# A two-layer graph kernel: loop unrolled into one stage order, first layer norm deferred, adjacency loaded in both layouts

**Trace summary.** One profiled execution on the slowest core, in us unless ns is written; L12 is line 12 of the kernel. 1 busy time (PEld: TensorE's weight loads), 2 busy tenths in 40 slices (PEclk: granted clock), 3 DMA queues, 4 the chain that ended last, 5 costly groups with the idle time before them and its releaser, 6 DMA issues.

```text
span 428.2 us, 6512 instructions
## 1 busy us (share of the span) xinstructions
PE 399.0 (93%) x2015; PEld 345.9 (81%) x2015; DVE 247.9 (58%) x846; ACT 188.1 (44%) x494; POOL 133.5 (31%) x140
## 2 busy tenths in 40 slices
PE   4999999999999999997999999979999999999760
PEld 3779887759888898995888999967898999977760
DVE  5775263453235856682276666651557666828994
ACT  1633322244225545446235446462255555435754
POOL 1122202005521432355313253255113322740451
PEclk9999999998999999998999999998999999999986
DMA  6400101001100010223000102220000000010011
GB/s 222 143 2 1 51 0 50 2 2 47 51 0 2 0 53 0 75 73 101 0 0 0 50 0 73 73 90 11 0 0 0 1 24 24 2 51 0 2 50 49
DMA packets 15509, 14.71 MB, mean 34 GB/s; under 512 B 1380, under 2 KB 10852, under 8 KB 15480
## 3 DMA queue, kind: packets, MB, share of 16 engines
q1 hardware_dynamic: 15192, 14.33, 10.7%
q10 hardware_dynamic: 288, 0.07, 0.1%
HBM read 10.20 MB, written 4.19 MB: 34 GB/s over the span
## 4 chain that ended last, share of the span: by engine, by line
PE 83%; DVE 8%; issue 3%; ACT 2%; DMA 2%; POOL 1%; SPq 1%; DVEq 0%; ACTq 0%; POOLq 0%
PE left L248 13%; PE left L249 13%; PE left L250 13%; PE right_pair L248 8%; PE right_pair L249 8%; PE right_pair L250 8%; PE wide L248 3%; PE wide L249 3%; PE wide L250 3%; DVE res L767 2%; DMA x_in<-in_x 2%; PE tail L250 1%; PE tail L249 1%; PE tail L248 1%; PE turn L958 1%
## 5 line engine op out<-in xcount | busy, mean ns | idle before, releaser
L515 POOL TENSOR_TENSOR adapt<-adapt 128x256 f32<-128x256 f32 x28 | 20.8, 742 | 88.6 <-ACT adapt L439 88.3
L693 DVE TENSOR_TENSOR Z<-right_pair,x_in 128x128 f32<-128x128 f32 x64 | 18.6, 290 | 51.2 <-ACT Z L398 51.2
L492 POOL TENSOR_TENSOR y0T_lo<-xt_in,y0T_hi 128x512 fp32r<-128x512 f32 x16 | 21.0, 1310 | 76.7 <-ACT y0T_hi L383 76.7
L396 ACT ACTIVATE Z_hi<-right_pair 128x128 fp32r<-128x128 f32 x64 | 17.4, 272 | 50.9 <-PE right_pair L250 50.9
L485 POOL TENSOR_TENSOR x_lo<-x_in,x_hi 128x512 fp32r<-128x512 f32 x16 | 20.7, 1291 | 56.3 <-ACT x_hi L375 56.3
L409 ACT ACTIVATE sd<-mv,eps_c 128x4 f32<-128x4 f32 x32 | 9.5, 297 | 58.1 <-DVE mv L714 58.1
L248 PE MATMUL left<-Z_hi,A3T_hi 128*128 128x512 f32 x64 | 26.6, 416 | 4.6 <-DVE Z L702 4.6
L439 ACT ACTIVATE adapt<-tail,a 128x256 f32<-128x256 f32 x56 | 23.4, 468 | 13.5 <-PE tail L250 13.5
L702 DVE TENSOR_TENSOR Z<-left,Z 128x512 f32<-128x512 f32 x16 | 10.9, 690 | 31.5 <-PE left L250 25.4
L415 ACT ACTIVATE outb<-res,nb,r 128x128 f32<-128x128 f32 x64 | 26.0, 482 | 5.9 <-DVE nb L730 5.9
L767 DVE SCALAR_TENSOR_TENSOR res<-wide,s,res 128x256 f32<-128x256 f32 x56 | 27.1, 484 | 2.0
(11 more groups left out here) (215 smaller groups left out, 1185.9 us busy)
## 6 DMA issues: line engine op xcount, KB each, us to landing
x_in<-in_x SPq DMA_DIRECT2D x16, 256.0 KB, 2.8
xt_in<-in_xT SPq DMA_DIRECT2D x16, 256.0 KB, 3.3
out<-outb SPq DMA_DIRECT2D x16, 256.0 KB, 2.5
x<-in_adj SPq DMA_DIRECT2D x4, 256.0 KB, 4.1
wp<-in_W SPq DMA_DIRECT2D x1, 192.0 KB, 4.8
wp_more<-in_W SPq DMA_DIRECT2D x1, 128.0 KB, 4.9
wp<-in_W SPq DMA_DIRECT2D x1, 128.0 KB, 6.3
bias_out<-in_bout SPq DMA_DIRECT2D x1, 128.0 KB, 6.1
```

What stands on the lines that cost most here:

```text
L396: nc.scalar.activation(Z2[0][:, t, b * D:(b + 1) * D], bank[:, 2 * D:3 * D], ACT.Copy)
L492: nc.gpsimd.tensor_tensor(yT[0][1][:, b % 2, :], xt_in[:, b, :], f32(yT[0][0][:, b % 2, :]), ALU.subtract).then_inc(xts_low, 1)
L515: nc.gpsimd.tensor_tensor(parts[:, 0, :, :], parts[:, 0, :, :], parts[:, 1, :, :], ALU.add).then_inc(adapt_sum, 1)
L693: v.tensor_tensor(Z0[:, t, b, :], bank[:, 0:D], x_in[:, b, t * D:(t + 1) * D], ALU.add).then_inc(inner_base, 1)
```

**Old kernel.**

| | before |
|---|---|
| time, median of three | 430.89 us |
| time, lowest and highest | 429.96 and 430.94 us |
| span of the profiled execution | 428.2 us |
| TensorE (PE) busy | 399.0 us, 93% |
| VectorE (DVE) busy | 247.9 us, 58% |
| ScalarE (ACT) busy | 188.1 us, 44% |
| GpSimd (POOL) busy | 133.5 us, 31% |
| chain that ended last | PE 83%, DVE 8%, issue 3%, ACT 2%, DMA 2% |

**Computes.**

```python
# x: (16, 512, 128), adj: (512, 512), all float32
def L0(x, adj, alpha, w, d, fc_w, fc_b):              # 8 linear Euler steps
    h = einsum('bnd,ed->bne', x, fc_w) + fc_b
    alph = sigmoid(alpha)[:, None]
    w_eff = w * clip(d, 0, 1) @ w.T
    for _ in range(8):
        ax = einsum('nm,bmd->bnd', adj, h)
        h = h + (alph * 0.5 * (ax - h) + h @ w_eff - h + x) / 8
    return h

def L1(x, adj, node_vec1, node_vec2, W, b):
    adaptive = softmax(relu(node_vec1 @ node_vec2), axis=1)
    outputs = [x]
    for m in (adj, adj, adaptive):                    # scale by row sums, order 2
        x1 = x * sum(m, axis=1)[None, :, None]
        outputs += [x1, x1 * sum(m, axis=1)[None, :, None]]
    return concatenate(outputs, axis=2) @ W + b

x = layernorm(x + L0(x, adj, ...))                    # LN1, eps 1e-5
out = layernorm(x + L1(x, adj, ...))                  # LN2, eps 1e-5
```

**Patch.** The hardware loop is gone: all groups are written out, and every engine, the DMA queue too, follows one list ORDER. The adjacency comes from the host in two tiled layouts, plain and transposed; the 16 transposes on TensorE are gone, and the gate is applied to the transposed one by a row that a matmul with ones spreads to all partitions. The identity and C are centered, so that R and O2 give rows with mean zero; the x that was added behind R is folded into R. W and the output bias are centered too. O2's sum h is transposed without LN1: LN2 does not change under a row's scale, so LN1's deviation multiplies only the bias and the epsilon of LN2. Statistics are a Square on ScalarE and a sum on VectorE instead of the batch-norm instructions. The next batch's y1 and y2 lie between the four inner products of a batch, and the next group's y1 stands ahead of the last inner product and so ahead of O1.

```diff
-        def run(engine, stages):
-            for stage in FIRST:
-                ...
-            with engine.Fori(1, G) as g:
-                for stage in STEADY:
-                    if stage[0] in stages:
-                        stages[stage[0]](g, *stage[1:])
-            for stage in LAST:
-                ...
+        ORDER = FIRST + [stage for g in range(1, G) for stage in steady(g)] + LAST
+        def run(stages):
+            for stage in ORDER:
+                if stage[0] in stages:
+                    stages[stage[0]](*stage[1:])
...
-        STEADY = [("sqrt",), ("splitx", 0), ("O1", 0), ("O1", 1), ("O1", 2), ("O1", 3), ("y1", 0),
-                  ("y2", 0), ("O2", 0), ("splitxT", 0), ("stat1", 0), ("O2", 1), ("stat1", 1),
-                  ("norm1", 0), ("splitx", 1), ("scale1", 0), ("O2", 2), ("stat1", 2), ("R", 0, 0),
...
+                *([("y1", n)] if g == 1 else []), ("O1", p, 0), ("O1", p, 1), ("O1", p, 2), ("O1", p, 3),
+                ("y2", n), *more[0], ("O2", p, 0), ("O2", p, 1), ("sq1", p, 0), ("T", p, 0), ("ss1", p, 0),
+                ("R", n, 0), *turns[0], ("sq1", p, 1), ("sd1", p, 0), ("O2", p, 2), ("ss1", p, 1), ("T", p, 1),
+                ("sd1", p, 1), ("R", n, 1), ("sq1", p, 2), ("y1", n + 1), ("O2", p, 3), ("W", p, 0, 0),
...
+                ("W", p, 3, 0), ("ss2", p, 2), ("R", n + 3, 0), *turns[3], ("nr2", p, 2), ("R", n + 3, 1), ("W", p, 3, 1),
+                ("R", n + 3, 2), *([("y1", n + 4)] if g < G - 1 else []), ("sq2", p, 3), ("R", n + 3, 3), ("ss2", p, 3),
+                ("nr2", p, 3)]
...
-        LAST = [("O1", 0), ("O1", 1), ("O1", 2), ("O1", 3), ("O2", 0), ("stat1", 0), ("norm1", 0),
-                ("O2", 1), ("scale1", 0), ("stat1", 1), ("O2", 2), ("norm1", 1), ("T", 0),
...
+        LAST = [("O1", L, 0), ("O1", L, 1), ("O1", L, 2), ("O1", L, 3), ("O2", L, 0), ("sq1", L, 0),
+                ("O2", L, 1), ("ss1", L, 0), ("T", L, 0), ("sq1", L, 1), ("sd1", L, 0), ("O2", L, 2),
+                ("ss1", L, 1), ("T", L, 1), ("W", L, 0, 0), ("sd1", L, 1), ("sq1", L, 2), ("O2", L, 3),
...
             # setup, VectorE
-                v.tensor_scalar(A[:, t, :].rearrange("p (b a) -> p b a", b=NT),
-                                       adj_in[:, t, :].rearrange("p (a b) -> p b a", b=NT),
-                                gcol[:, t:t + 1], None, ALU.mult).then_inc(a_step, 1)
+                dve.wait_ge(adjT_loaded[t], 16)
+                v.tensor_tensor(AT[:, t, :], left[1][:, :], AT[:, t, :], ALU.mult).then_inc(at_step, 1)
...
             # LN1, VectorE
-            def stat1(g, u):
-                dve.wait_ge(left_drained, left_use(("O2", u), g) + 1)
-                stats(LN[0], x2[:, u, :, :], u, ln1_stat, STAT * (NT * (g - 1) + u))
...
+            def sum1(g, u):
+                q = NT * g + u
+                dve.wait_ge(sq1_done, q + 1)
+                v.tensor_reduce(ss[0][:, u, :], sq[:, 0, :, :], AX.X, ALU.add).then_inc(ss1_step, 1)
+                dve.wait_ge(ss1_step, STAT * q + 1)
+                v.tensor_scalar(var[0][:, u, :], ss[0][:, u, :], 1.0 / (4 * D), EPS / 4,
+                                ALU.mult, ALU.add).then_inc(ss1_step, 1)
...
             # LN1, ScalarE
-            def scale1(g, u):
-                act.wait_ge(ln1_norm, NORM * (NT * (g - 1) + u + 1))
-                for b in range(GB):
-                    last = scale(LN[0], b, u, x2[:, u, b, :], x2[:, u, b, :])
-                last.then_inc(x2_ready, 1)
+            def square1(g, u):
...
+                nc.scalar.activation(sq[:, 0, :, :], h[:, u % 2, :, :], ACT.Square).then_inc(sq1_done, 1)
...
             # W, VectorE
-                v.tensor_tensor(r, pair[:, :, 0:D], bias_out[:, :, :], ALU.add).then_inc(mixed, 1)
+                for t in range(2):
+                    b = 2 * half + t
+                    last = v.scalar_tensor_tensor(res[:, u % 2, b, :], bias_c[:, :], sd[0][:, u, b:b + 1],
+                                                  pair[:, t, 0:D], ALU.mult, ALU.add)
+                last.then_inc(mixed, 1)
...
             # T, TensorE
-                pe.wait_ge(x2_ready, q + 1)
...
+                pe.wait_ge(left_drained, left_at[("O2", g, u)] + 1)
...
             # setup, TensorE: gone
-                    for mt in range(NT):
-                        turned_a = pe.transpose((left + right)[mt][:, t * P:(t + 1) * P],
-                                                A[:, t, mt * P:(mt + 1) * P], ident[:, :])
```

More of the change, by code:

```diff
@@ L41, in graph_resnorm_kernel @@
     VROW = (3, 1, 2)
+    MIX = 3
+    STAT = 2
+    NORM1 = 3
+    NORM2 = 4
     ctx = ExitStack()
@@ L81, in graph_resnorm_kernel @@
         U = [sb(f"U_{part}", [P, NT, GB * D], F32R) for part in ("hi", "lo")]
[L82 to L89, removed]
+        hs = sb("hs", [P, 4, GB, D])
+        h = hs[:, 0:2, :, :]
+        sq = hs[:, 2:4, :, :]
+        hT = [sb(f"hT_{part}", [P, 2, GB, D], F32R) for part in ("hi", "lo")]
+        late = sb("late", [P, 4, GB, D])
+        res = late[:, 0:2, :, :]
+        outb = late[:, 2:4, :, :]
+        adapt = [sb(f"adapt{i}", [P, 2, 2, D]) for i in range(2)]
+        ss = [sb(f"ss{l}", [P, NT, GB]) for l in (1, 2)]
+        var = [sb(f"var{l}", [P, NT, GB]) for l in (1, 2)]
+        root = [sb(f"root{l}", [P, NT, GB]) for l in (1, 2)]
+        inv = [sb(f"inv{l}", [P, NT, GB]) for l in (1, 2)]
+        quo = [sb(f"quo{l}", [P, NT, GB]) for l in (1, 2)]
+        sd = [sb(f"sd{l}", [P, NT, GB]) for l in (1, 2)]
+        r2 = sb("r2", [P, NT, GB])
         alpha_in = sb("alpha_in", [P, NT])
+        gdiag = sb("gdiag", [P, NT, P])
+        ones = sb("ones", [P, P])
         esum = sb("esum", [P, NT, 4])
@@ L166, in graph_resnorm_kernel @@
[L166 to L177, removed]
[1 row of a table removed]
+        sq1_done, ss1_step, rt1_done, sd1_step = map(sem, ("sq1_done", "ss1_step", "rt1_done", "sd1_step"))
@@ new lines, in graph_resnorm_kernel @@
+        turn_made, hT_high, hT_low = map(sem, ("turn_made", "hT_high", "hT_low"))
+        wide_made, mixed, tail_taken, adapt_sum, res_full = map(
+            sem, ("wide_made", "mixed", "tail_taken", "adapt_sum", "res_full"))
+        sq2_done, ss2_step, rt2_done, nr2_step, out_ready = map(
+            sem, ("sq2_done", "ss2_step", "rt2_done", "nr2_step", "out_ready"))
+        stored = [sem(f"stored{i}") for i in range(2)]
+        FIRST = [("splitx", 0), ("C1",), ("C2",), ("AT", 0), ("AT", 1), ("AT", 2), ("AT", 3), ("C34",),
[4 rows of a table added]
@@ L185, in graph_resnorm_kernel @@
-                 ("gbias",), ("R", 3, 2), ("R", 3, 3), ("coef",), ("base", 0), ("base", 1),
-                 ("base", 2), ("base", 3)]
-        STEADY = [("sqrt",), ("splitx", 0), ("O1", 0), ("O1", 1), ("O1", 2), ("O1", 3), ("y1", 0),
[13 rows of a table removed]
-        LAST = [("O1", 0), ("O1", 1), ("O1", 2), ("O1", 3), ("O2", 0), ("stat1", 0), ("norm1", 0),
[7 rows of a table removed]
[L209 to L217, removed]
-            per = len(left_uses(STEADY))
-            order = LAST if isinstance(g, int) and g == G else STEADY
-            return per * g + (left_uses(FIRST).__len__() - per + left_uses(order).index(stage))
@@ new lines, in graph_resnorm_kernel, with places @@
+        ORDER = FIRST + [stage for g in range(1, G) for stage in steady(g)] + LAST
+        def places(*names):
+            return {stage: i for i, stage in enumerate(s for s in ORDER if s[0] in names)}
+        left_at = places("y1", "y2", "O1", "O2")
+        y_at = places("y1", "y2")
+        w_at = places("W")
+        free_left = left[left_at[("O2", L, 2)] % 2]
+        MIX_BANKS = [(wide, tail[:, :].rearrange("p (t c) -> p t c", t=2)),
+                     (right_pair, free_left[:, :].rearrange("p (t c) -> p t c", t=2))]
@@ L227, in mix_set @@
         def mix_set(g, half):
-            return half if is_last(g) else 0
+            return half if g == L else 0
         def mix_before(g, at):
-            return at - 1 if is_last(g) else at
-        def left_bank(stage, g):
-            if is_last(g) and stage == ("O2", NT - 1):
-                return left[0]
-            order = FIRST if isinstance(g, int) and g == 0 else \
-                LAST if isinstance(g, int) and g == G else STEADY
-            return left[left_uses(order).index(stage) % 2]
@@ L241, in y_use @@
-        def y_use(i, b, g):
-            order = FIRST if isinstance(g, int) and g == 0 else STEADY
-            ys = [s for s in order if s[0] in ("y1", "y2")]
-            return len(ys) * g + ys.index((f"y{i}", b))
+            return at - 1 if g == L else at
         def three(pe, bank, weights, moving, first, last):
@@ L286, in _, with load @@
+            def load(t):
+                sp.dma_start(AT[:, t, :], adjT[:, t, :]).then_inc(adjT_loaded[t], 16)
+            load(0)
+            load_x(0)
+            for t in range(1, NT):
+                load(t)
+            load_x(1)
             for t in range(NT):
```

(259 more changed lines are left out.)

640 lines of the change are left out of this document (332 added, 308 removed), and 24 rows, old and new, of tables (FIRST, LAST, STEADY).

**Predicted.** The prediction took TensorE to bound the kernel from about 12 to 394 us, VectorE behind it. Sum: 430.9 - 8 + 1.5 - 4 - 1 = about 419.5 us, between 411 and 427.

**After the run.** Change in run time: +0.97%.

The changed kernel takes 434.22 us (median of 4 runs, 433.97 to 435.80); the kernel before took 430.66 us beside it. The ratio is 1.0097, with a 95% interval of 1.0072 to 1.0121. The forecast was 419.5 us.

The account below looks back on a forecast made before the run.

Parts of the forecast that it names:

- the loop's returns: TensorE at the loop's two returns: 2.3 us waits and half clock behind them go, 2 x (2.3 + 1.6), about 8 us won.
- new waits: Around O1's draining, which O2 has only y2 to hide: 1 to 2 us given back, 1.5 in the sum.
- the tail: After the groups: LN1 leaves the path to the transposes, VectorE saves about 1 us per tile of four, 4 us won.
- the start: Setup: transposes go, x arrives earlier, products with A queue behind slower GpSimd splits; 1 us gained, with 3 either way.
- The way to the other side: Groups and start: TensorE waits some 1 us at twelve places, with a later start; about 434 us; slower given 0.10.

**Why the forecast was wrong.**

The forecast was 419.5 us: 8 us won at the loop's returns, 1.5 us given back for new waits, 4 us won in the tail, 1 us won at the start. Measured were 434.2 us. The main cause is the rewritten setup: with the old adjacency loading and setup order put back into the changed kernel it takes 427.3 us, 6.9 us less, and is faster than the kernel before (430.2 us beside it).

**The loop's returns: right.** The forecast priced two stops of 2.3 us and the half clock behind each at about 8 us. With the 1.5 us for new waits that made 6.5 us net, and between the first and the last group the changed kernel takes 7.0 us less. The loop written out alone, with nothing else changed, takes 422.0 us instead of 430.2, 8.2 us less, 7.9 us of it in that stretch. The forecast had put this down to the loop's boundary and to a product moved ahead of it together. It is the boundary: VectorE shows 2.79 us between the loop's marks before it drains the first bank of O1, and in the written-out loop that instruction starts 0.08 us after the one before it. The Trainium skill, Advanced Engine Details and Errata, section Control Flow Timing, gives a compare-and-branch about 108 ns. The whole return measured here is 2.79 us, and what it does beside the branch no run here shows.

**The start: this step failed, and it cost most.** The forecast counted 1 us gained: the transposes go and x comes earlier, against slower splits on GpSimd. It set work that goes against work that comes and did not follow the chain of waits. The first y2 started at 42.1 us instead of 34.0, and group 1 at 113.8 instead of 105.3. The batches x did come earlier, and GpSimd split the first at 6.5 us instead of 11.3, but TensorE no longer waited for it. The 16 transposes that were taken away had run while TensorE waited for x anyway, so taking them away won nothing. In their place came a chain behind alpha's load in which every step waits for the last: the diagonal of the gate (1.89 us), the gate's row (2.08 us), two products and copies of C, and a split on GpSimd (1.28 us), so that the first large product began at 15.0 us instead of 12.7. Then the order put the sums for R ahead of the last low parts of A^2 on VectorE. With only the order put back, and both layouts still loaded, the kernel took 431.1 us: 3.1 of the 6.9 us are order. The other 3.8 us, by subtraction, are the loading path together with A^2 formed in four open banks; no run separates these two.

The idle start also leaves TensorE slow: the first products follow each other at 0.43 us and later at 0.23 us. That is the spacing that the kernel before shows where the granted clock was 0.50, that is 1.2 of 2.4 GHz, behind a wait of 2.3 us. The clock column of the changed kernel's profile shows 1.00 there. But the kernel with four result buffers in the last group has the same setup, and its windows show the slow clock at the same spacing, from the fourth product on:

```profile
17.00:19.00 2.00, 2.00 (x8) 1.63 (x7) 0.00 (x0) 0.00 (x0) 0.86 (x1) 0.50 0.10 26
```

Nine products at 0.20 us more each are 1.8 us, an estimate from the spacing in the changed kernel; how much of it reached the first y2 no run shows. The Trainium skill, TensorE: Matmul & The Clock Gate, Part 1, says that the slow clock is the default and activity lifts it. All three stretches agree with that.

**The tail: this step failed, and its sign too.** The forecast took LN1's saved VectorE time, 4 us, off the end. The tail, from the last group's first O1, took 61.2 us instead of 58.7. The saving itself came: from VectorE's first drain of O2 in the last group to the end, VectorE is busy 30.5 us instead of 34.3, 3.8 us less, and the sum over 512 elements takes 679 ns where 0.69 us was priced. What failed is the premise that VectorE's own work sets the end. The windows (window, its length, busy time of PE, PEld, DVE, ACT and POOL, clock, DMA share, GB/s), before and after:

```profile
384.60:428.20 43.60, 26.99 (x149) 23.91 (x147) 34.31 (x136) 23.56 (x60) 11.71 (x16) 0.88 0.08 25
```

```profile
386.40:432.20 45.80, 27.68 (x148) 25.05 (x147) 30.51 (x84) 18.93 (x52) 11.71 (x16) 0.83 0.08 23
```

VectorE had the time and waited. There are two result buffers, before and after, so the W sums of a tile wait until ScalarE has scaled the tile two before. The new order brings that scaling later, because LN2's sum now waits for a square on ScalarE first. VectorE takes the last steps of LN2 for tile 1 only behind both halves of tile 2, where they stood between the halves. For tile 0 they now stand behind the LN1 sum and the transposes' low part of tile 3, which the kernel before took after them. With four result buffers in the last group the kernel took 431.9 us, 2.3 us less, and the tail 58.7 us, as before. So even without that ring the lighter norms won nothing there. One wait stays in that kernel: VectorE's last sum waits 1.86 us for its square, which ScalarE takes only behind the scaling of the tile before.

**The way to the other side: right in its number mostly by luck.** As the strongest way to a slower kernel the forecast named 434 us, for some twelve new stops of TensorE in the groups, 1 us each, and a later start. The later start came, and larger, but the groups hardly stopped: from O1 to O1 the first two take 85.6 us, and 85.3 to 85.6 with the loop alone written out. Deferred LN1 and the new product order moved them by less than 1 us (257.2 us in all, against 256.3), because TensorE was full there either way.

**The sum.** In the spans, 8.5 us lost up to the first group, 7.0 won in the groups and 2.5 lost in the tail give 4.0 us. With the old setup and four result buffers together the kernel takes 425.2 us, 9.0 us less, near the sum of both alone (9.2). The last 3.2 us above the loop alone (422.0 us) stay open. Most of them, 2.4 us by the traces, lie between the first y2 and group 1; a stretch of lower clock there, worth 1.7 us in one profile, is not shown to be the change's.

**What to carry to other kernels.**

Taking work off the engine that bounds a kernel wins nothing where that engine waits for a load anyway: follow the chain of the setup, step by step, before its busy time is counted as saved. When a norm is deferred or split over two engines, look at what frees the buffers behind it, because a ring of two buffers turns a later root into a wait two tiles on; here 3.8 us less work on VectorE came with a tail 2.5 us longer. And try the smallest part of a large change alone: here, writing out the loop took two lines and won 8.2 us.

**What the runs showed of the hardware.**

A loop's return cost VectorE 2.79 us, and TensorE 2.3 us of waiting and some 1.5 us at half clock behind it. The loop also kept table loads: on ScalarE's timeline in the kernel before, one stands at the head of each of the three groups, and with the loop written out only the first is left. The chain of waits at the return does not run through it, so it is not shown to cost time. At the first return it reads:

```profile
196.91 1.28 ACT L453 ACT_TABLE_LOAD   x1
```

A split matmul of 512 columns follows the one before at 0.23 us at full clock and at 0.43 us where the granted clock is 0.50.

A VectorE step on two 128x4 tiles takes 0.16 us, but where it starts beside a GpSimd add it ends with it by the profile: in the changed kernel's tail such a step took 0.73 us from 416.44 us, and GpSimd's add 0.73 us from 416.42 us.
